# Each sequence passes all stages by itself, with every engine's order written out, and the mixer in plain fp32

## The chip, the cores and the metric

The kernel runs on the eight NeuronCores of one Trainium2 chip. The batch has 16 sequences of 128 rows of 256 channels; each core takes two sequences, and there is no exchange between cores. The metric is the device time of the slowest core, in microseconds (us). A core has five engines with queues of their own: TensorE (PE; its weight loads, PEld, overlap its products), VectorE (DVE), ScalarE (ACT), GpSimd (POOL), and SyncE (SP), which here only issues DMA transfers. Each engine runs its instructions in the order in which they are written and waits on semaphores.

## The reference, cut to what matters

A decoder layer in three sub-layers, each of the form x = layernorm(x + sublayer(x)):

```
mixer:   q, k, v = split(rms(x) @ w_qkv.T);  q, k = rms(q), rms(k);  w = exp(k)
         y = sigmoid(q) * cumsum(w * v) / (cumsum(w) + 1e-6)        # over the 128 rows
         u, g = split(y @ w_swiglu.T);   out = x + (u * silu(g)) @ w_out.T
attention: ln_out = ln(h);  q, k, v, qx = fp8_linear(ln_out, one scale vector each)
         kx, vx = split(ctx @ w_kv_x.T);  q, k, qx, kx normed per head (128 wide)
         16 query heads on 8 key heads, over the sequence itself and over ctx
         out = round_fp8(concat / smooth) @ wproj.T * scales
experts: top 2 of 8 by softmax(x @ Wr + br);  h1 = x @ W1 + b1 + low-rank part of the expert
         a = gelu(h1);  out = (weighted a) @ W2 + weighted b2 + low-rank part of the output
```

The mixer's feed-forward is 1024 wide (eight chunks of 128), and so is the expert layer's.

## The kernel before

Both sequences of a core pass each stage together. In the mixer and the expert layer the two sequences are the 256 columns of one product; in attention the work is 16 units (`UNITS`), eight groups of four query heads (`PHASES`: four of self-attention, four over ctx) times two sequences, with the two sequences in turn.

Weights come as 39 chunks of 128 x 1024 fp32 (`CHUNKS`), loaded by SP in that order into a ring of ten slots (`load_weights`, L292). For the mixer, for kx and vx, and for q, k, v the products run in the format fp32r: a value is split into a high and a low half (`split_high` on ACT, L316; `split_low` on POOL, L324, or `split_low_dve` on DVE, L332). Where both sides are split, a product becomes three (`three`); where the left side is already rounded to fp8 (`xq`), it becomes two (`project`, L557). The hidden rows of the mixer are split too (`hidt`, L887 and L1123). Scores, weighing, the output projection and the expert layer are plain fp32, and the profile records an fp32 product as two records, an fp32r product or a transpose as one.

The mixer: transposes, qkv products (L645), squares on ACT, roots on POOL, exponents, the running sums as one product with a triangle of ones (`cum`, L669), the quotient y, then per chunk gate and up (L686), silu, `hid`, and the product down (L698). Then the norm of both sequences, the transposed rows `("in",)` at L355, four scaled and fp8-rounded versions of them (`steps_of`, `round_off`, L1148 to L1176), and the projections.

Per unit: scores (L574), row maximum on DVE (L1203), exponent on ACT (L938), reciprocal, normalisation on POOL (`normalise`, L1048), transpose, copy on ACT (L945), weighing (L593), and the fp8 rounding of the result: scale, clip, step on DVE (L1212 to L1154), sum on POOL (`add_step`, L1054), difference on DVE (L1226), then the output projection (L604). Between the units stand the projections of later groups with their head norms: statistics on DVE (L443), root on POOL for both sequences at once (`head_root`, L464, 8 columns), application on DVE for the first sequence and on ACT for the second (L489, L500), transpose and a copy on ACT (L532).

The expert layer waits for the last unit: norm, transposes, router logits (L754), the low-rank input (L757), top-2 choice on DVE in small dependent steps, and per chunk `plain`, `base`, gelu, `change`, gelu, `down`, the weighted mix on POOL and DVE, `output` (L767 to L811).

What sets the order: each engine's block is a program of loops with lags (`for n in lagged`), the same pattern for every unit. Where PE would stand idle, `stay_busy` (L361) issues transposes into a spare bank.

Of the kernel before, what the change touches and what calls it, by code (L numbers as in the profile page):

```python
# [44 lines left out]
LEFT_OUT = -1e30  # L51

WIDTH = 1024
RAW_RING = 10
SPLIT_RING = 9

CHUNKS = ([("qkv", 0), ("qkv", 1), ("kx", 0), ("vx", 0), ("kx", 1), ("vx", 1), ("ug", 0), ("ug", 1), ("out", 0),
           ("ug", 2), ("ug", 3), ("out", 1), ("k", 0), ("q", 0), ("v", 0), ("k", 1), ("v", 1), ("q", 1), ("q", 2), ("q", 3)]
          + [c for a in range(4) for c in (("proj", a), ("q", a + 4))]
          + [("proj", a) for a in range(4, PHASES)]  # L60
          + [("low", 0), ("w1", 0), ("w1", 1), ("b1", 0), ("a2", 0), ("w2", 0), ("w2", 1)])
NUMBER = {c: n for n, c in enumerate(CHUNKS)}
FOLDED = ("q", "k", "v")
WHOLE = ("proj", "low", "w1", "b1", "a2", "w2")
SPLIT = [c for c in CHUNKS if c[0] not in WHOLE]
SPLIT_NUMBER = {c: n for n, c in enumerate(SPLIT)}

ON_VECTOR = {c for c in SPLIT if c[0] in FOLDED or c[0] in ("qkv", "vx") or c == ("ug", 0)}

LOW_AT = {c: sum((d in ON_VECTOR) == (c in ON_VECTOR) for d in SPLIT[:n + 1]) for n, c in enumerate(SPLIT)}  # L70
# [3 lines left out]
VARIANTS = {"k": 1, "q": 0, "v": 2, "qx": 3}  # L74
# [10 lines left out]
TURNS = [("x",), ("ctx",), ("y",), ("kx", 0, 0), ("kx", 0, 1), ("in",), ("kx", 1, 0), ("kx", 1, 1), ("k", 0, 0), ("q", 0, 0), ("k", 0, 1)]  # L85
for _n in range(UNITS + 1):
    if _n >= 1:
        TURNS.append(("p", _n - 1))
    if 1 <= _n <= SEQS:
        TURNS.append(("k", 1, _n - 1))  # L90
    if (_n + 1) // SEQS < PHASES:
        TURNS.append(("q", (_n + 1) // SEQS, (_n + 1) % SEQS))
TURNS += [("xt",), ("mask", 0), ("mask", 1), ("choice", 0), ("choice", 1)]
TURN = {e: n for n, e in enumerate(TURNS)}

PROJECTED = [(kind, c, t) for kind, c in ([("k", 0), ("q", 0), ("v", 0), ("k", 1), ("v", 1)] + [("q", a) for a in range(1, PHASES)])
             for t in range(SEQS)]
PROJ_RING = 3  # L100
PROJ_BANKS = [0, 1, 2, 3, 4, 5, 4, 5, 0, 1] + [(2 + j) % PROJ_RING for j in range(SEQS * (PHASES - 1))]

NORMS = [("k", 0), ("q", 0), ("k", 1)] + [("q", a) for a in range(1, PHASES)]
NORM = {c: n for n, c in enumerate(NORMS)}
QN_RING = 4
NORM_RING = 4


# [4 lines left out]


def three(left, right):

    return ((left[0], right[0]), (left[1], right[0]), (left[0], right[1]))


def build(nc, a, out):  # L120
    whole = ExitStack()
    with whole:
        def new(name, shape, dt=F32, stack=whole):
            return stack.enter_context(nc.sbuf_tensor(name, shape, dt))

        def pair(name, shape, stack=whole):
            return [new(name + h, shape, F32R, stack) for h in ("_high", "_low")]
# [9 lines left out]
        split = pair("split", [P, SPLIT_RING, WIDTH])  # L137
# [3 lines left out]
        half_neg = new("half_neg", [P, 2 * UNIT])  # L141
        recips = new("recips", [P, 4 * DC])
# [7 lines left out]
        ln_den = new("ln_den", [P, 2, SEQS])  # L150
        ln_rstd = new("ln_rstd", [P, 2, SEQS])
        head_stats = new("head_stats", [P, NORM_RING, SEQS, UNIT, 3])
        head_rstd = new("head_rstd", [P, 2, SEQS, UNIT])
        head_shift = new("head_shift", [P, 2, UNIT])
        kx_stats = new("kx_stats", [P, 2, SEQS, UNIT, 3])
        kx_rstd = new("kx_rstd", [P, 2, SEQS, UNIT])
# [152 lines left out]
        def split_high(act, *chunks):  # L309
            for c in chunks:  # L310
                n, s = NUMBER[c], SPLIT_NUMBER[c]
                wait_loaded(act, c)
                if s >= SPLIT_RING:
                    wait_used(act, *SPLIT[s - SPLIT_RING])
# [1108 lines left out]
```

## Time and profile before

| | |
|---|---|
| median of 3 runs | 230.05 us (229.57 to 232.21) |
| the profiled execution | 230.46 us |
| its span on the slowest core | 228.7 us (cores 225.0 to 228.7) |
| mean granted TensorE clock of the cores | 0.960 to 0.996 |
| busy: PE, DVE, ACT, POOL | 191.7, 155.6, 125.0, 108.2 us |
| read from HBM | 20.62 MB |

The profile is of one execution, and times in it are counted from the first instruction of the core. Busy time is what an engine spends in instructions; the ends of PE's records are modelled and overlap, so PE's pace is read from start to start. PEclk is the clock granted to PE as a share of 2.4 GHz. "Idle before" names what ended a wait.

### The profile page before, as it was taken

What the parts mean: (1) busy time and instruction counts of PE and PEld (TensorE: products, weight loads), DVE (VectorE), ACT (ScalarE), POOL (GpSimd) and SP (SyncE); (2) the same over time, 40 slices, a digit from 0 to 9 for tenths busy, and PEclk for the clock granted to TensorE, in tenths of its full rate; (3) what the DMA queues carried; (4) which work ended last, traced back from release to release, by engine and by line L of the source; (5) the groups of instructions that cost most, each with busy time, mean ns of one, the idle gap of its engine ahead of it and who ended that gap; (6) DMA issues with size and microseconds to landing.
All of it is one profiled execution on the core that took longest, in us unless ns stands there. A gap on an engine that the chain in (4) does not pass through costs nothing.

```text
span 228.7 us, 3366 instructions; the slowest of 8 cores (225.0 to 228.7 us)
## 1 busy us (share of the span) xinstructions
PE 191.7 (84%) x1073; PEld 163.0 (71%) x1073; DVE 155.6 (68%) x360; ACT 125.0 (55%) x328; POOL 108.2 (47%) x125
## 2 busy tenths in 40 slices
PE   0596899794978985988989899999987989899990
PEld 0484488794966775777979798888876877677770
DVE  0672495999489799789999996866459447322154
ACT  4566578688493849995947475756440034131200
POOL 3064466599707675647575757485440100212121
PEclk9999699998599998899999999999999999999997
DMA  6999925966020220200414031502000000000001
GB/s 167 285 317 355 337 81 156 332 213 196 29 92 0 92 71 25 92 1 3 130 55 128 14 128 56 187 1 92 0 4 0 0 0 3 0 0 0 0 3 46
DMA packets 6208, 21.09 MB, mean 92 GB/s; under 512 B 688, under 2 KB 816, under 8 KB 6192
## 3 DMA queue, kind: packets, MB, share of 16 engines
q1 hardware_dynamic: 6192, 20.89, 28.5%
q8 instruction: 9, 0.15, 0.3%
q14 instruction: 7, 0.06, 0.1%
HBM read 20.62 MB, written 0.26 MB: 91 GB/s over the span
## 4 chain that ended last, share of the span: by engine, by line
PE 26%; POOL 23%; issue 19%; DVE 13%; ACT 10%; DMA 5%; SPq 2%; POOLq 0%; DVEq 0%; ACTq 0%
POOL fsum L1054 7%; POOL head_rstd L464 7%; DMA raw<-in_vx 5%; POOL probs L1048 4%; PE region L767 4%; PE p_last L604 2%; PE region L698 2%; PE region L803 2%; DVE hidt_low L1123 2%; PE region L660 2%; PE region L686 2%; ACT probs L938 2%; PE turn L355 2%; PE cum L361 2%; DVE split_low L332 2%
## 5 line engine op out<-in xcount | busy, mean ns | idle before, releaser
L604 PE MATMUL p_last<-raw,catq 128*128 128x256 f32 x128 | 31.2, 386 | 4.6 <-DVE catq L1226 4.6
L1048 POOL TENSOR_TENSOR probs<-probs,precip 128x512 f32<-128x512 f32 x16 | 17.2, 1078 | 31.8 <-DVE precip L1207 31.8
L604 PEld LDWEIGHTS p_last<-raw,catq 128*128 128x128 f32 x128 | 23.1, 190 | 9.3 <-DVE catq L1226 6.8
L938 ACT ACTIVATE probs<-cum,negmax 128x128 f32<-128x128 f32 x64 | 22.6, 374 | 5.8 <-DVE negmax L1203 5.0
L324 POOL TENSOR_TENSOR split_low<-raw,split_high 128x1024 fp32r<-128x1024 f32 x7 | 17.8, 2552 | 16.4 <-ACT split_high L316 16.4
L332 DVE SCALAR_TENSOR_TENSOR split_low<-raw,fold,split_high 128x512 fp32r<-128x512 f32 x24 | 24.3, 1049 | 0.0
L945 ACT ACTIVATE pt<-turn 128x512 f32<-128x512 f32 x16 | 9.7, 604 | 24.7 <-PE turn L355 24.6
L1071 POOL TENSOR_TENSOR part<-act,weight 128x256 f32<-128x256 f32 x8 | 6.0, 754 | 29.7 <-ACT act L989 18.7
L557 PE MATMUL region<-split_high,xq 128*128 128x512 f32 x38 | 16.9, 444 | 2.8 <-DVE xq L1176 2.8
L1203 DVE TENSOR_REDUCE negmax<-cum 128x4 f32<-128x512 f32 x16 | 11.0, 687 | 11.9 <-PE cum L574 11.9
L464 POOL TENSOR_TENSOR head_rstd<-head_rstd,half_neg 128x8 f32<-128x8 f32 x10 | 17.1, 1711 | 0.8
L1054 POOL TENSOR_TENSOR fsum<-fy,fstep 128x512 f32<-128x512 bf16 x14 | 17.5, 1247 | 0.0
L316 ACT ACTIVATE split_high<-raw,fold 128x512 fp32r<-128x512 f32 x24 | 16.0, 729 | 0.0
L557 PE MATMUL region<-split_low,xq 128*128 128x512 f32 x38 | 15.5, 407 | 0.0
L316 ACT ACTIVATE split_high<-raw 128x1024 fp32r<-128x1024 f32 (+1 forms) x12 | 12.2, 1026 | 4.3 <-DMA raw<-in_qkv 1.8
L983 ACT ACTIVATE act<-region,vec 128x256 f32<-128x256 f32 x8 | 3.8, 474 | 18.4 <-PE region L803 17.3
L938 ACT ACTIVATION_READ_ACCUMULATOR probs<-cum,negmax 128x1 f32 x64 | 13.7, 214 | 0.0
L361 PE MATMUL cum<-ident 128*128 128x128 f32 x101 | 13.6, 284 | 0.0
L489 DVE TENSOR_SCALAR qn<-region,head_stats,head_rstd 128x128 f32<-128x128 f32 x36 | 12.3, 404 | 1.7 <-POOL head_shift L475 1.5
L1340 DVE TENSOR_TENSOR mixed<-act,cum 128x256 f32<-128x256 f32 x8 | 3.4, 421 | 14.8 <-PE cum L811 14.2
L443 DVE BATCH_NORM_STATS2 head_stats<-region 128x6 f32<-128x256 f32 x34 | 12.6, 416 | 0.8 <-PE region L557 0.8
L532 ACT ACTIVATE qt<-turn,vec 128x512 f32<-128x512 f32 x16 | 12.8, 801 | 0.0
(222 smaller groups left out, 538.7 us busy)
## 6 DMA issues: line engine op xcount, KB each, us to landing
raw<-in_q SPq DMA_DIRECT2D x8, 512.0 KB, 6.0
raw<-in_proj SPq DMA_DIRECT2D x8, 512.0 KB, 3.8
raw<-in_ug SPq DMA_DIRECT2D x4, 512.0 KB, 14.5
raw<-in_w SPq DMA_DIRECT2D x4, 512.0 KB, 4.1
raw<-in_kx SPq DMA_DIRECT2D x2, 512.0 KB, 9.1
raw<-in_vx SPq DMA_DIRECT2D x2, 512.0 KB, 10.7
raw<-in_out SPq DMA_DIRECT2D x2, 512.0 KB, 15.9
raw<-in_k SPq DMA_DIRECT2D x2, 512.0 KB, 12.9
```

The costliest lines, as they stand in the source:

```text
L316: last = act.activation(split[0][:, s % SPLIT_RING, cols], raw[:, n % RAW_RING, cols], ACT.Identity, scale=scale)
L324: pool.tensor_tensor(split[1][:, s % SPLIT_RING, cols], raw[:, n % RAW_RING, cols], split[0][:, s % SPLIT_RING, cols].bitcast(F32), ALU.su ...
L332: last = dve.scalar_tensor_tensor(split[1][:, s % SPLIT_RING, cols], raw[:, n % RAW_RING, cols], scale, split[0][:, s % SPLIT_RING, cols]. ...
L361: pe.transpose(cum[:, 0, 0:P], ident[:], ident[:])
L443: last = dve.bn_stats(stats[:, h:h + 2, :].rearrange("p h s -> p (h s)"), heads[:, h:h + 2, :].rearrange("p h d -> p d h"))
L464: return pool.tensor_tensor(rstd, rstd, half_neg[:], ALU.pow)
L532: act.activation(to, bank_of((kind, c, t)).rearrange("p (h t) -> p h t", h=UNIT), ACT.Identity, bias=lnv[:, 2 * ln + 1:2 * ln + 2], scale= ...
L557: mm = pe.matmul(bank_of_item(kind, c, t), left, right, start=k == 0, stop=k == len(parts) - 1)
L604: mm = pe.matmul(p_out[:, t, :], catq[:, n % 4, h, :], whole_weights("proj", a, slice(h * D, (h + 1) * D)), start=n == 0 and h == 0, stop= ...
L938: last = act.activation(probs[:, n % 2, h, :], p_score[:, h, :], ACT.Exp, bias=negmax[:, n % 2, h:h + 1], accum_out=psums[:, n % 2, h:h + 1])
L1048: pool.tensor_tensor(probs[:, n % 2], probs[:, n % 2], precip[:, n % 2, :].unsqueeze(2).to_broadcast([P, UNIT, P]), ALU.mult).then_inc(p_n ...
L1054: pool.tensor_tensor(csum[:, n % 2], cy[:, n % 2], cstep[:, n % 2], ALU.add).then_inc(cat_sum, 1)
```

## The change

- **One sequence at a time.** Every stage is written per sequence: products of 128 columns where there were 256, vector operations half as wide, twice as many. The attention units have a free order (`ORDER`): sequence 0 is ahead, sequence 1 follows, and both are mixed. The expert layer of sequence 0 begins before the attention of sequence 1 has ended. Each sequence is stored by itself.
- **The mixer, kx and vx in plain fp32.** No chunk of theirs is split, nor `hid`; only the twelve chunks of q, k and v are (`SPLIT`). x goes unnormed into the qkv product, and its rms factor is taken into account in the scales of k, q and v.
- **Norms per item.** Each of 24 items (q, k and now kx too) has its own root of four columns; the shift for ACT is one operation on DVE; who applies is given by a table.
- **POOL's low halves.** A low half of a scaled chunk on POOL is now two operations of 512 columns: scale the raw piece in place, then subtract.
- **The order.** No loops: each engine's block is a list of some 150 to 350 calls. The orders of loads, splits, projections, banks and transposes are tables to fit. The ring of raw chunks has 13 slots, the split ring 8. No `stay_busy` is left.

The core of the diff:

```diff
-RAW_RING = 10
-SPLIT_RING = 9
-
-CHUNKS = ([("qkv", 0), ("qkv", 1), ("kx", 0), ("vx", 0), ("kx", 1), ("vx", 1), ("ug", 0), ("ug", 1), ("out", 0),
+RAW_RING = 13
+SPLIT_RING = 8
+ORDER = [(0, 0), (1, 0), (2, 0), (0, 1), (3, 0), (1, 1), (4, 0), (5, 0), (2, 1), (3, 1), (6, 0), (7, 0), (4, 1), (5, 1), (6, 1), (7, 1)]
+CHUNKS = [("qkv", 0), ("qkv", 1), ("ug", 0), ("ug", 2), ("out", 0), ("kx", 0), ("ug", 3), ("k", 0), ("v", 0), ("k", 1), ("ug", 1),
...
-        def stay_busy(pe, count):
...
+                def gate_up(pe, g):
+                    t, k = divmod(g, FC)
+                    need(pe, "ug", k // 2)
+                    wait_taken(pe, ("y", t))
...
+                    wait(pe, hid_done, g - 1)
+                    for m in range(2):
                         for c in range(DC):
...
+                            mm = pe.matmul(p_gu[g % 2][:, m * P:(m + 1) * P], whole_weights("ug", k // 2, slice(at, at + P)),
+                                           yt[:, t, c, :], start=c == 0, stop=c == DC - 1, skip_group_check=True)
+                    mm.then_inc(gu_done, 1)
...
+                qkv_second(pe, 1)
+                project(pe, ("kx", 0, 0))
+                cumulate(pe, 0)
+                cumulate(pe, 1)
+                turn_y(pe, 0)
...
+                def split_low(pool, c, part):
+
+                    pool.wait_ge(high_done, SPLIT_NUMBER[c] + 1)
+                    low, rows, high, scale = piece_of(c, part)
+                    if scale is not None:
+                        pool_chain(pool, pool.tensor_scalar(rows, rows, scale, None, ALU.mult))
+                    pool.tensor_tensor(low, rows, high, ALU.subtract).then_inc(low_done["pool"], 1)
...
+                def head_root(pool, item):
+
+                    n = NORM[item]
+                    pool.wait_ge(stat_done, n + 1)
...
+                    pool_chain(pool, pool.tensor_scalar(rstd, head_stats[:, n % NORM_RING, :, 2], 1.0 / P, LN_EPS, ALU.mult, ALU.add))
+                    pool.tensor_tensor(rstd, rstd, half_neg[:, 0:UNIT], ALU.pow).then_inc(rooted, 1)
...
+                split_low(pool, ("q", 0), 0)
+                mixed_root_of(pool, 0)
```

How it moves instructions, at three places. First PE, at the end of the mixer, before:

```order
L698 MATMUL region<-split_low,hidt_high 128x256
L361 MATMUL cum<-ident 128x128 x4
L355 MATMUL turn<-ident,kt_cross 128x128 x4
L361 MATMUL cum<-ident 128x128 x4
L355 MATMUL turn<-ident,kt_cross 128x128 x4
L361 MATMUL cum<-ident 128x128 x10
L355 MATMUL turn<-ident,xn 128x128 x4
L355 MATMUL turn<-ident,kt_cross 128x128 x4
L361 MATMUL cum<-ident 128x128 x20
L557 MATMUL region<-split_high,xq 128x512
```

and PE at the same place now (L523 is `gate_up`, L535 `mix_down`, `xn` the normed rows of sequence 0, L551 the first projection):

```order
L535 MATMUL region<-raw,hid 128x256
L347 MATMUL turn<-ident,xn 128x128 x2
L523 MATMUL region<-yt,raw 128x128 x4
L535 MATMUL region<-raw,hid 128x256
L523 MATMUL region<-yt,raw 128x128 x4
L535 MATMUL region<-raw,hid 128x256
L523 MATMUL region<-yt,raw 128x128 x4
L535 MATMUL region<-raw,hid 128x256
L551 MATMUL p_last<-split_early_high,xq 128x512
```

Where fillers stood between the turn of the normed rows and the first projection, the mixer steps of sequence 1 stand now. Second POOL, ahead of the root of the mixer's norm (L1273, `mixed_root_of(0)`), the last pieces of low halves as they stand now:

```order
L1296 TENSOR_SCALAR raw<-raw,fold 128x512
L1297 TENSOR_TENSOR split_early_low<-raw,split_early_high 128x512
L1296 TENSOR_SCALAR raw<-raw,fold 128x512
L1297 TENSOR_TENSOR split_late_low<-raw,split_late_high 128x512
L1273 TENSOR_TENSOR ln_rstd<-ln_den,half_neg 128x2
L1296 TENSOR_SCALAR raw<-raw,fold 128x512
L1297 TENSOR_TENSOR split_late_low<-raw,split_late_high 128x512
L1279 TENSOR_TENSOR fsum<-fy,fstep 128x512
```

In all eight such pairs and two head roots stand ahead of that root, where before the context keys' normalisation stood. Third PE, from the last units into the router, before:

```order
L604 MATMUL p_last<-raw,catq 128x256 x8
L361 MATMUL cum<-ident 128x128 x28
L355 MATMUL turn<-ident,resid 128x128 x4
L361 MATMUL cum<-ident 128x128 x10
L754 MATMUL p_last<-raw,xt 128x8 x4
```

and now (L601 is `project_out`, L583 `weigh`, L617 and L620 `route`, L645 `plain`):

```order
L583 MATMUL cum<-pt,v_cross 128x256 x2
L601 MATMUL p_last<-raw,catq 128x256 x4
L347 MATMUL turn<-ident,resid 128x128 x2
L617 MATMUL turn<-raw,xt 128x8 x2
L620 MATMUL turn<-xt,raw 128x128 x2
L645 MATMUL region<-xt,raw 128x128 x2
L601 MATMUL p_last<-raw,catq 128x256 x4
L347 MATMUL turn<-ident,wide_mask 128x128
L645 MATMUL region<-xt,raw 128x128 x2
```

The router of sequence 0 now stands between the output projections of sequence 1.

## Rows read from the trace of the kernel before

**Rows 1.** The page's busy us, share of the span and instructions.

```profile
PE 191.7 (84%) x1073; PEld 163.0 (71%) x1073; DVE 155.6 (68%) x360; ACT 125.0 (55%) x328; POOL 108.2 (47%) x125
```

**Rows 2.** Windows: length, busy of each engine, PEclk, DMA share, GB/s.

```profile
35.00:82.70 47.70, 40.19 (x262) 36.37 (x263) 39.72 (x85) 35.40 (x67) 31.01 (x28) 0.93 0.43 133
100.00:160.00 60.00, 56.87 (x340) 50.32 (x340) 51.30 (x121) 39.62 (x137) 37.45 (x43) 1.00 0.22 76
```

**Rows 3.** PE's groups by form: busy us, mean ns, idle before; the fillers.

```profile
L361 PE MATMUL cum<-ident 128*128 128x128 f32 x101 | 13.6, 284 | 0.0
```

**Rows 4.** PE's timeline: start us, us, operation; the milestones.

```profile
23.83 3.42 PE L669 MATMUL cum<-w_wv,upto 128*128 128x512 f32 x4 [1.97 <-DVE w_wv L1108]
...
35.04 0.39 PE L686 MATMUL region<-xnt_high,split_high 128*128 128x256 f32 x1
35.26 0.28 PE L686 MATMUL region<-xnt_high,split_low 128*128 128x256 f32 x1
35.38 0.28 PE L686 MATMUL region<-xnt_low,split_high 128*128 128x256 f32 x1
...
63.24 0.60 PE L355 MATMUL turn<-ident,xn 128*128 128x128 f32 x4
...
82.71 1.05 PE L574 MATMUL cum<-kt_self,qt 128*128 128x128 f32 x8
...
221.59 1.03 PE L837 MATMUL cum<-raw,lora 128*128 128x256 f32 x4
```

**Rows 5.** PE's timeline in the steady state, from one pair of units to the next.

```profile
119.98 1.99 PE L604 MATMUL p_last<-raw,catq 128*128 128x256 f32 x8 [0.60 <-DVE catq L1226]
121.81 1.03 PE L593 MATMUL cum<-pt,v_self 128*128 128x256 f32 x4
122.68 1.05 PE L574 MATMUL cum<-kt_self,qt 128*128 128x128 f32 x8
123.57 0.60 PE L355 MATMUL turn<-ident,probs 128*128 128x128 f32 x4
123.92 0.48 PE L557 MATMUL region<-split_high,xq 128*128 128x512 f32 x1
...
124.94 0.60 PE L355 MATMUL turn<-ident,qn 128*128 128x128 f32 x4
125.37 1.89 PE L604 MATMUL p_last<-raw,catq 128*128 128x256 f32 x8
...
131.44 1.99 PE L604 MATMUL p_last<-raw,catq 128*128 128x256 f32 x8 [0.62 <-DVE catq L1226]
```

**Rows 6.** The chain that ended last: start us, us, what; its longest transfer.

```profile
5.05 12.41 DMA raw<-in_vx
```

**Rows 7.** DVE's timeline in the first 50 us.

```profile
12.12 2.38 DVE L1097 TENSOR_TENSOR in_gain<-recips,vec 128x8 f32<-128x8 f32 x1
...
28.01 3.35 DVE L1114 RECIPROCAL den<-den 128x512 f32<-128x512 f32 x1
...
39.04 1.93 DVE L1123 TENSOR_TENSOR hidt_low<-hid,hidt_high 128x256 fp32r<-128x256 f32 x1
...
49.10 0.40 DVE L1123 TENSOR_TENSOR hidt_low<-hid,hidt_high 128x256 fp32r<-128x256 f32 x1
```

**Rows 8.** ACT's groups by form: high halves of scaled chunks.

```profile
L316 ACT ACTIVATE split_high<-raw,fold 128x512 fp32r<-128x512 f32 x24 | 16.0, 729 | 0.0
```

**Rows 9.** POOL's groups by form: low halves, roots, and the operation ahead of them.

```profile
L324 POOL TENSOR_TENSOR split_low<-raw,split_high 128x1024 fp32r<-128x1024 f32 x7 | 17.8, 2552 | 16.4 <-ACT split_high L316 16.4
...
L464 POOL TENSOR_TENSOR head_rstd<-head_rstd,half_neg 128x8 f32<-128x8 f32 x10 | 17.1, 1711 | 0.8
...
L463 POOL TENSOR_SCALAR head_rstd<-head_stats 128x8 f32<-128x8 f32 x10 | 4.1, 408 | 1.2 <-DVE head_stats L443 0.6
...
L1017 POOL TENSOR_TENSOR ss_qk<-ss_qk,half_neg 128x4 f32<-128x4 f32 x1 | 1.0, 1015 | 0.1
```

**Rows 10.** POOL's timeline: the low half that runs beside DVE's eight columns.

```profile
12.09 2.38 POOL L324 TENSOR_TENSOR split_low<-raw,split_high 128x1024 fp32r<-128x1024 f32 x1 [6.21 <-ACT split_high L316]
```

More of the change, by code:

```diff
@@ new lines, in pieces, with wait_split @@
+        def pieces(kind, at):
+            if kind == "proj":
+                return [(slice(c * BANK, (c + 1) * BANK), None) for c in range(DC)]
+            variant = VARIANTS["qx" if kind == "q" and at >= PHASES // 2 else kind]
+            return [(slice(c * BANK, (c + 1) * BANK), fold[:, variant, c:c + 1]) for c in range(DC)]
+        def wait_split(eng, kind, at):
+            for by in ("dve", "pool"):
+                done = [n + 1 for n, piece in enumerate(LOWS[by]) if piece[:2] == (kind, at)]
+                if done:
+                    eng.wait_ge(low_done[by], done[-1])
@@ L745, in _, with turn_heads @@
-                stay_busy(pe, 28)
-                pe.wait_ge(ln_done, 3)
-                turns(pe, ("xt",), by_channel(resid))
-                stay_busy(pe, 10)
-                wait_taken(pe, ("xt",))
-                need(pe, "low", 0)
-                for t in range(SEQS):
+                        mm = pe.matmul(bank_of_item(item), left, right, start=k == 0, stop=k == len(parts) - 1)
+                    mm.then_inc(projected, 1)
+                def turn_heads(pe, item):
+                    wait_normed(pe, item)
+                    turns(pe, item, [qn[:, NORM[item] % QN_RING, h, :] for h in range(UNIT)])
@@ new lines, in route, with turn_mask @@
+                    for c in range(DC):
+                        mm = pe.matmul(turn[:, n % 2, 0:P], whole_weights("low", 0, slice(A1.start + c * P, A1.start + (c + 1) * P)),
+                                       xt[:, c, t * P:(t + 1) * P], start=c == 0, stop=c == DC - 1, skip_group_check=True)
+                    mm.then_inc(turned, 1)
+                def turn_mask(pe, k, t):
+                    pe.wait_ge(masks_done, 2 * t + k + 1)
+                    turns(pe, ("mask", t, k), [wide["mask"][:, t, k, :]])
@@ L1326, in _ @@
-                for k in range(2):
-                    step_on(dve.tensor_reduce(top[k][:], weighted[k][:], AX_X, ALU.add))
-                dve.wait_ge(step, steps[0])
-                for k in range(2):
-                    dve.tensor_copy(weight_rows[k][:], top[k][:].unsqueeze(2).to_broadcast([P, SEQS, P])).then_inc(rows_done, 1)
-                for k in range(2):
-                    spread("choice", k, weighted[k])
-                chain(dve.tensor_tensor(wsum[:], top[0][:], top[1][:], ALU.add))
```

2429 lines of the change are left out of this document (1523 added, 906 removed), and 10 rows, old and new, of tables (CHUNKS, PROJECTED, TURNS).

## The prediction

> **What bounds the kernel now.** I read the page's busy shares first [rows 1]: TensorE (PE) is busy 84% of 228.7 us, VectorE (DVE) 68%, ScalarE (ACT) 55%, GpSimd (POOL) 47%. No engine is full, so the next view is the stretches [rows 2]. From 100 to 160 us PE is close to full (56.87 of 60 us) at the 2.4 GHz level; from 35.0 to 82.7, the mixer's tail and the front of attention, it looks busy (40.19 of 47.7) at a mean granted clock of 0.93. Much of that, and of the router after 177, is not work: `stay_busy` issues 101 idle transposes, 13.6 us busy [rows 3], where PE would wait for one norm or one top-2 choice of both sequences. The timeline [rows 4] gives the milestones: the gate and up products start at 35.04, the normed rows are turned at 63.24, the first scores start at 82.71, the last product at 221.59. A wait of 1.97 us stands before 23.83, and after it PE is at 1.2 GHz: four records of 512 columns take 3.42 us.
>
> One steady pair of units [rows 5] goes from 119.98 to 131.44, 11.46 us. Starts give PE's price of each piece, an fp32 product being two records: output projection 1.8, weighing 0.87 (two products of 256 columns, so 0.435 each), scores 0.89 (four of 128, so 0.222 each), four transposes 0.35 to 0.43, a projection of four fp32r products of 512 columns 1.02 (0.255 each). That is 5.3 us of work a unit, 10.6 in 11.46: 93% of PE's rate. So attention is PE-bound with small holes; front and router are chains.
>
> **The change, and PE's work.** Counted by these starts (0.43 per record of 512 columns at full clock is half of the 0.855 of [rows 4]), the changed kernel has 192 transposes x 0.109 = 20.9; fp32 products of 128 columns, 64 gate/up, 64 scores, 100 in router and experts, 228 x 0.222 = 50.6; of 256 columns 134 x 0.435 = 58.3; of 512 columns 22 x 0.86 = 18.9; 96 fp32r x 0.255 = 24.5; eight router products 0.4. Sum **173.6 us**. Halving the width in the experts costs PE nothing by these prices (128 columns take half of 256). The mixer in fp32 costs it some: a gate and up step of both sequences was 12 fp32r products, 12 x 0.12 = 1.44 by the starts at 35.26 and 35.38, now 8 x 0.222 = 1.78; a context projection was 6 x 0.255, now 2 x 0.86; mixer and context together about +6 us. In return the splitting of eleven mixer chunks and of `hid` leaves ACT, DVE and POOL. The 101 fillers leave PE.
>
> **To the first gate product.** The first ten loads have the same sizes in the same order of issue. The chunk in the sixth slot landed at 17.46 [rows 6]; it now holds ("kx", 0), and PE's order has its projection ahead of both `cumulate`. PE is idle before it, as before 23.83, so four records of 512 at half clock: 17.5 + 3.4 = 20.9. Behind it on DVE stand the head statistics 0.8, the negation, `weigh_values` 0.4; then the sum on PE, denominator 0.4, reciprocal at half of 3.35 [rows 7], quotient 0.4, turn: 25.5. ACT meanwhile has one exponent, two chunk splits (two operations of 0.73 each [rows 8]) and a table load ahead of `keep_y`, which I count as 1.5 us more: 27. Gate and up start at **27** instead of 35.04.
>
> **To the first scores.** To `turn_in` of sequence 0 PE has 12 gate/up steps (10.7), 10 mix products (4.4), two head turns and one y turn (1.1), about 1.5 of first latency and 1.7 of half clock: 46.4. The chain behind it (scale, clip, steps, round off, project, statistics, root, apply, turn, keep) was 82.71 - 63.24 = 19.5 us for both sequences [rows 4]. With one sequence the scaling and rounding are half as wide, the roots and fixed costs are not: between 9.7 and 19.5, I take the middle, 14.6. First scores at **61**, instead of 82.71. Under this chain lie the last gate/up steps of sequence 1 and seven projections, which have to be done anyway.
>
> POOL can delay it: nine pieces of low halves, each now a TENSOR_SCALAR and a TENSOR_TENSOR of 512 columns, and two roots, of which eight pieces and both roots stand ahead of `mixed_root_of(0)`. The second operation is half of 2552 ns [rows 9], 1.28. The first has no row: at least the 408 ns of 8 columns, at most the half of 2552 of a two-input operation, 1.28. I take 0.8. From 23.7 (first high half) 8 x 2.1 + 2 x 1.4 gives 43.3, ahead of need; with 1.28, 47.2, about 2 us late. The root of 4 columns took 1015 ns against 1711 of 8 [rows 9], so 24 single roots cost POOL about 24 x 1.3 = 31 where 12 double ones cost 21 plus the shifts and the context normalisation, which moves to DVE and ACT. POOL's sum is some 125 us of 205: cover enough, if the order is right. By the Trainium skill (GPSIMD Engine Reference, Engine selection) a one-input operation runs at about line rate on GpSimd; by that the missing price would be near 0.5 us and POOL would be early everywhere.
>
> **After the first scores.** PE has done 42.3 us (qkv 5.2, two context projections 3.4, sums 1.7, gate/up 14.2, mix 7.0, seven projections 7.1, 34 transposes 3.7), so 131 are left. Counted in the same way (calls in the written order by the mean durations of their forms before), DVE has about 80 us in the same stretch up to the experts, ACT 80, POOL 77, against PE's 98: nothing else is full, but all are in order and written into one another. The router's and the last unit's chains, 20 us with little work before, now lie beside the other sequence's units and experts; only the last eight expert steps stand alone, and the experts ran with small holes before. I take the 93% of [rows 5] throughout: 131 / 0.93 = 141, PE ends at **202**.
>
> **The end.** From the start of the last products 221.59 plus their 0.9 to the span's end 228.7 are 6.2 us; one sequence saves about 1.1 (addition, statistics, apply at half width): 5.1. The store of sequence 0 is long gone. Span 207.1; the execution's own time is 1.8 above its span (230.46 to 228.7), and 0.4 above the median 230.05. Forecast **209 us**.
>
> **Rivals.**
> *Nearly full PE (0.20).* The written order fills even the 7%: chain at its lower end (scores at 56), 131 / 0.97 = 135, then 6.9 (the end and what lies outside the span): 198. For it: PE's work has two independent sources at every point. Against: fixed orders made from assumed durations meet real ones.
>
> *DVE and POOL in each other's way (0.20).* Beside POOL's low half of 2.38 us at 12.09 an eight-column product of DVE lasts 2.38 [rows 7, 10], and `hidt_low` of 256 columns 1.93 at 39.04 where it is 0.40 at 49.10. The change keeps POOL busy with 16 such pieces and lets DVE do 16 roundings, 32 expert parts and 8 pieces beside it. If each of about 50 after the first scores waits half of a POOL operation at 60% of the time, 50 x 0.33 = 17 us on DVE, half of it on PE's path, and the five pieces between the gate steps add 1.2 each, 6 us: 209 + 14 = 223. This is a mechanism of the trace; the Trainium skill (SBUF — State Buffer, two separate sides) states it as an exclusive lock on a shared port pair that a DVE operation with two SBUF inputs and a GpSimd operation hold for the whole instruction, and by that rule, the trace agrees, this case is the stronger the more POOL is used.
>
> *Clock falls at waits (0.09), the slower side.* The fillers kept PE at 2.4 GHz across waits. Without them a wait like that before 23.83, 2 us, is followed by about 3.4 us at half clock, 1.7 lost: 3.7 each. Ideal packing gives 61 + 131 + 6.9 = 199; from (230.5 - 199) / 3.7 = nine such waits after the first scores the change gains nothing, ten to twelve give 236 to 243. The places are the units, where PE stands in order at `turn_probs` or `project_out`. Against: at those places the waits were 0.6 us [rows 5] with the clock at 1.00 from 100 to 160 us [rows 2].
>
> *Only the front moves (0.04).* PE falls back to the 82% it had from 82.71 on with fillers left out (115 us of work in 139.8): 61 + 160 + 6.9 = 228, within 1%.
>
> **Numbers.** The main case has 0.47, with 204 to 215 as its own range. The range reaches from the nearly full case, 198, to the port case, 223; outside are the two last rivals and what lies under the first. About 1% is what a measurement of this kernel can tell from no change. Faster by over 1%: 0.88; within 1%: 0.04; slower: 0.08.
>
> **What would show it.** Gate products near 27 (PE's first L523 record), the first score record (L567) near 61, last PE record near 202, PE's busy time about 185 to 195 in 207. Wrong: the sixth load landing later than 17.5; DVE's roundings (512 columns, two inputs) longer than before in the mean; slices of PEclk below 9 after 70 us; POOL's new TENSOR_SCALAR over 1.3 us, or PE idle behind `mixed_root_of`; PE waits over 1 us for ACT or DVE inside the units. If PE's pieces of 128 columns start more than 0.13 us apart per record, the work sum is wrong.

## The result, and the profile after

The changed kernel takes 227.14 us (median of four executions, 226.87 to 227.73), the kernel before 230.56 beside it on the same chip (229.57 to 232.21): a ratio of 0.984, with a 95% interval of 0.980 to 0.989. The forecast was 209 us with a range of 198 to 223; the gain is 3.4 us where 21 were forecast. The profiled execution took 227.36 us, its slowest core 225.6. All medians here and below leave out executions in which the cores of one die took over 1% longer than those of the other at a lower clock, or which were over 1.5% above the fastest.

The page's busy times, where [rows 1] stood before:

```profile
PE 189.8 (84%) x1064; PEld 154.3 (68%) x1064; DVE 148.2 (66%) x416; ACT 122.0 (54%) x352; POOL 136.4 (60%) x161
```

POOL has 28 us more than in [rows 1], and 11 more than the forecast's 125. Of PE's 189.8 us nothing is filler now; before, 13.6 were [rows 3]. The windows of three stretches (length, then busy of PE, PEld, DVE, ACT, POOL, then PEclk, DMA share, GB/s), beside [rows 2]:

```profile
27.00:61.00 34.00, 26.25 (x168) 23.78 (x167) 20.25 (x48) 13.77 (x35) 27.24 (x22) 0.90 0.20 73
61.00:100.00 39.00, 33.18 (x171) 24.61 (x169) 29.40 (x80) 29.10 (x76) 29.75 (x35) 0.96 0.42 143
100.00:160.00 60.00, 54.57 (x297) 44.99 (x298) 43.36 (x104) 43.07 (x136) 44.54 (x47) 0.97 0.11 41
```

In the first stretch, where the forecast had PE full with the gate products and POOL early, POOL is the busiest engine. The two operations of its low half, by form (busy us, mean ns, idle before), where [rows 9] had one of 2552 ns for twice the width:

```profile
L1296 POOL TENSOR_SCALAR raw<-raw,fold 128x512 f32<-128x512 f32 x16 | 27.2, 1701 | 2.4 <-ACT split_early_high L319 2.4
L1297 POOL TENSOR_TENSOR split_early_low<-raw,split_early_high 128x512 fp32r<-128x512 f32 x11 | 14.8, 1342 | 0.9
```

The operation without a row before, for which the forecast had bounds of 0.41 and 1.28 and took 0.8, lasts 1.70 us in the mean. It has one input and is longer than the two-input one behind it. How that reaches PE is read from the chain of waits (start, length, what), which from 23.03 to 49.67 is POOL's own row; its last part:

```profile
43.16 1.55 POOL raw L1296
44.78 1.27 POOL split_early_low L1297
46.05 1.55 POOL raw L1296
47.68 1.26 POOL split_late_low L1297
48.94 0.70 POOL ln_rstd L1273
49.67 0.80 DVE xn L1516
50.51 0.69 PE turn L347 x2
```

`ln_rstd` L1273 is `mixed_root_of(0)`. DVE had its input ready at 43.3 (L1511 and L1512 at 43.05 and 43.12), just as POOL started two more pieces, and then waited for the root:

```profile
43.12 0.14 DVE L1512 TENSOR_SCALAR ln_den<-ln_mv 128x1 f32<-128x1 f32 x1
49.67 0.79 DVE L1516 TENSOR_SCALAR xn<-resid,ln_mv,ln_rstd 128x256 f32<-128x256 f32 x1 [6.20 <-POOL ln_rstd L1273]
```

PE's milestones in the timeline (start, length, in brackets the wait before), against [rows 4]:

```profile
26.23 0.94 PE L523 MATMUL region<-yt,raw 128*128 128x128 f32 x7
50.51 0.69 PE L347 MATMUL turn<-ident,xn 128*128 128x128 f32 x2 [6.05 <-DVE xn L1516]
68.68 1.13 PE L567 MATMUL cum<-kt_self,qt 128*128 128x128 f32 x8
73.89 3.51 PE L551 MATMUL region<-raw,ctxt 128*128 128x512 f32 x4 [3.64 <-DMA raw<-in_vx]
77.90 1.88 PE L551 MATMUL region<-raw,ctxt 128*128 128x512 f32 x4
101.50 0.66 PE L347 MATMUL turn<-ident,qn 128*128 128x128 f32 x4 [1.70 <-ACT qn L1018]
117.28 0.47 PE L551 MATMUL region<-split_early_high,xq 128*128 128x512 f32 x1 [2.60 <-POOL split_early_low L1297]
220.41 0.70 PE L689 MATMUL p_last<-raw,lora 128*128 128x256 f32 x2
```

The first gate product is at 26.2 (forecast 27), the normed rows at 50.5 (46.4), the first scores at 68.7 (61), the last product at 220.4 (about 201). So 7.7 us are lost up to the first scores and, with the last product's 0.7 counted, 11.4 after them (68.7 to 221.1 instead of 61 to 202); the end is 0.6 shorter than its 5.1, and 1.8 lie outside the span, as forecast. Three waits of 6.05, 3.64 and 2.60 us stand on PE's way, and behind each it runs at the lower of its two levels, 1.2 GHz: the same four records of 512 columns take 3.51 us at 73.89 and 1.88 at 77.90.

The clock is not equal on the eight cores, and the time is the slowest core's. In the four executions the cores' spans go from 218.9 to 226.0 us. In the profiled one the wait at the norm is 6.04 to 6.06 us on every core, but the first scores come at 65.5 to 71.6. Between the two PE waits 0.4 to 2.7 us ahead of the projection `("q", 2, 0)`, 0.81 on the core shown. The bank of that projection is free when ACT has read the heads of `("k", 0, 0)` in it (L1018), and in ACT's written list `split_high(("q", 3))` stands ahead of that. Its chunk takes a slot of the ring that the mixer's last products free; it was issued at 56.4 and landed at 61.2:

```profile
64.05 0.47 PE L551 MATMUL p_last<-split_late_high,xq 128*128 128x512 f32 x1 [0.81 <-issue]
```

```profile
61.23 1.33 ACT L319 ACTIVATE split_late_high<-raw,fold 128x512 fp32r<-128x512 f32 x2 [3.54 <-DMA raw<-in_q]
62.47 1.49 ACT L1018 ACTIVATE qn<-p_last,head_shift,head_rstd 128x128 f32<-128x128 f32 x4
```

On the eight cores ACT waits 3.1 to 5.4 us there. So the ring of loads is late already ahead of the first scores.

### The profile page after: what moved, and what is told of

It is laid out like the page before. It is cut to its first block, busy times and chain, and to the rows that moved or that the text cites. A ratio compares the mean times of both kernels' runs of the same rounds, so it can differ in the third digit from the quotient of the medians.

```text
span 225.6 us, 3724 instructions; the slowest of 8 cores (219.1 to 225.6 us)
## 1 busy us (share of the span) xinstructions
PE 189.8 (84%) x1064; PEld 154.3 (68%) x1064; DVE 148.2 (66%) x416; ACT 122.0 (54%) x352; POOL 136.4 (60%) x161
## 4 chain that ended last, share of the span: by engine, by line
PE 43%; POOL 27%; DMA 8%; issue 8%; DVE 7%; ACT 4%; SPq 1%; POOLq 0%; DVEq 0%; ACTq 0%
POOL raw L1296 10%; PE p_last L601 8%; POOL split_early_low L1297 7%; PE turn L347 5%; PE region L551 5%; PE cum L583 4%; POOL head_rstd L1289 4%; DMA raw<-in_vx 4%; PE region L486 3%; DMA ctx_in<-in_ctx 3%; PE cum L567 3%; PE region L645 2%; PE region L523 2%; POOL fsum L1307 2%; PE region L659 2%
## 5 line engine op out<-in xcount | busy, mean ns | idle before, releaser
L601 PE MATMUL p_last<-raw,catq 128*128 128x256 f32 x128 | 30.5, 381 | 0.6 <-DVE catq L1650 0.6
L1296 POOL TENSOR_SCALAR raw<-raw,fold 128x512 f32<-128x512 f32 x16 | 27.2, 1701 | 2.4 <-ACT split_early_high L319 2.4
L1289 POOL TENSOR_TENSOR head_rstd<-head_rstd,half_neg 128x4 f32<-128x4 f32 x24 | 24.9, 1036 | 2.0
L1307 POOL TENSOR_TENSOR fsum<-fy,fstep 128x512 f32<-128x512 bf16 x16 | 19.5, 1219 | 10.8 <-DVE fstep L1531 10.8
L601 PEld LDWEIGHTS p_last<-raw,catq 128*128 128x128 f32 x128 | 23.5, 190 | 3.8 <-DVE catq L1650 1.0
L1018 ACT ACTIVATE qn<-region,head_shift,head_rstd 128x128 f32<-128x128 f32 x44 | 16.6, 466 | 11.6 <-DVE head_shift L1581 11.6
L1323 POOL TENSOR_TENSOR part<-act,weight 128x128 f32<-128x128 f32 x16 | 7.7, 486 | 24.1 <-ACT act L1081 13.6
L523 PEld LDWEIGHTS region<-yt,raw 128*128 128x128 f32 x128 | 18.4, 212 | 1.6 <-issue 0.8
L523 PE MATMUL region<-yt,raw 128*128 128x128 f32 x128 | 18.8, 295 | 0.0
L347 PE MATMUL turn<-ident,qn 128*128 128x128 f32 x96 | 14.6, 280 | 3.4 <-DVE qn L1591 1.7
L551 PE MATMUL region<-raw,ctxt 128*128 128x512 f32 x24 | 13.0, 668 | 3.6 <-DMA raw<-in_vx 3.6
L551 PE MATMUL region<-split_early_high,xq 128*128 128x512 f32 x28 | 13.1, 466 | 3.3 <-POOL split_early_low L1297 2.6
L1297 POOL TENSOR_TENSOR split_early_low<-raw,split_early_high 128x512 fp32r<-128x512 f32 x11 | 14.8, 1342 | 0.9
L1650 DVE TENSOR_TENSOR catq<-fsum,fstep 128x512 fp32r<-128x512 f32 x16 | 11.9, 741 | 2.4 <-POOL fsum L1307 2.4
## 6 DMA issues: line engine op xcount, KB each, us to landing
raw<-in_out SPq DMA_DIRECT2D x2, 512.0 KB, 14.6
```

Of the source, the lines that this page charges most:

```text
L347: mm = pe.transpose(turn[:, n % 2, k * P:(k + 1) * P], block, ident[:])
L523: mm = pe.matmul(p_gu[g % 2][:, m * P:(m + 1) * P], whole_weights("ug", k // 2, slice(at, at + P)), yt[:, t, c, :], start=c == 0, stop=c = ...
L551: mm = pe.matmul(bank_of_item(item), left, right, start=k == 0, stop=k == len(parts) - 1)
L601: mm = pe.matmul(p_out[:, t, :], x, w, start=n == 0 and h == 0 and k == 0, stop=n == UNITS - 1 and h == UNIT - 1 and k == len(pairs) - 1, ...
L1018: done = act.activation(qn[:, NORM[item] % QN_RING, h, :], heads[:, h, :], ACT.Identity, bias=head_shift[:, n, h:h + 1], scale=head_rstd[: ...
L1289: pool.tensor_tensor(rstd, rstd, half_neg[:, 0:UNIT], ALU.pow).then_inc(rooted, 1)
```

## The experiments

All times below are medians; the kernel before, beside them on the same chip, took 230.9 to 231.5 us. To weigh reasons against each other I also replayed the written lists, with their semaphores, using the durations of the trace after; some expectations name this replay. It is an estimate from measured rows, not a measurement.

**e1, e2: POOL's operation away.**

```
 def split_low(pool, c, part):
-    if scale is not None:
-        pool_chain(pool, pool.tensor_scalar(rows, rows, scale, None, ALU.mult))      # e1: without this
     pool.tensor_tensor(low, rows, high, ALU.subtract)    # e2: tensor_scalar(low, rows, scale, None, ALU.mult) in its place
```

> The changed kernel without POOL's in-place scaling (TENSOR_SCALAR of 128x512, 16 of them, 27.2 us on POOL at 1.70 us each); the low halves on POOL are then the unscaled rows minus the high halves, so this part of the result is left out. Theory A (POOL's unpriced operation is the cause): the pieces ahead of the first mixer norm cost 1.27 instead of 2.9 us, so POOL no longer ends last there, the norm's wait of 6 us falls to under 1, the chain's 9.9% of POOL L1296 goes, and the time falls by 10 to 18 us, to 209 to 217. Theory B (the price is only part; the two-input operations of POOL still hold up DVE, PE's clock still falls after waits, and fixed orders keep the rest): the first scores come about 4 to 6 us earlier, and the end moves by about as much, 5 to 8 us, to 219 to 222. Theory C (PE's fixed order or DMA binds anyway): under 3 us.

> POOL's low-half piece as one TENSOR_SCALAR (rows times scale into the low half) without the subtraction behind it; the subtraction is left out. A piece costs POOL 1.57 us instead of 1.27 in e1. In the changed kernel's trace POOL's two-input operations of 128x512 held up every DVE operation with two SBUF inputs that started under them, its TENSOR_SCALAR held up hardly any of these. If only POOL's time counts, e2 is equal to e1 or up to 5 us slower (16 x 0.3). If the hold-ups of DVE count, e2 is faster than e1 by 1 to 5 us although POOL works longer.

e1 leaves out the scaling and e2 the subtraction, so neither computes the layer. e1 took 217.7 us (two executions, 216.8 and 218.7), e2 215.3 (ratio to before 0.932, 0.927 to 0.936). POOL fell to 110.9 and 116.6 us. So the operation is worth 9 us where it stands: more than theory B's 5 to 8, less than A's 10 to 18. PE's waits in e1 (total us, times, longest) show that another wait took over at once:

```profile
PE region L551 <- DMA raw<-in_vx: 4.5, 1, 4.5
PE turn L347 <- DMA resid<-in_x: 4.4, 1, 4.4
PE region L523 <- DVE hid L1499: 2.0, 1, 2.0
```

The 6 us at the norm are gone (turn of xn at 43.7, first scores at 62.9). e2 is 2.5 us faster than e1 although POOL works 5.7 us longer, as was expected if the hold-ups of DVE count: DVE's busy time is 146.1 in e1 and 142.7 in e2. But the spans of their best cores are nearly equal, 205.7 and 205.4, and in the profiled executions e1's slowest core had a mean clock of 0.964 against 0.992 for e2's. So the difference lies in the slower cores, with their waits and their clock, and whether the hold-ups by themselves cost time is not separated by this pair.

**e3, e4, e6: only the order, at two places.**

```
 # e3, POOL's list                          # e4, loads
+mixed_root_of(pool, 0)                     -... ("q", 3), ("q", 4), ("q", 5), ("proj", 1), ("proj", 2), ("vx", 0), ...
 split_low(pool, ("v", 0), 0)               +... ("q", 3), ("vx", 0), ("q", 5), ("proj", 1), ("proj", 2), ("q", 4), ...
 split_low(pool, ("q", 0), 0)
-mixed_root_of(pool, 0)                     # e6: both
```

> Only order: on POOL the mixer norm's root of sequence 0 stands ahead of two low-half pieces (the second half of v, first half of q0) instead of behind them. The rows of the changed kernel: the variance was ready at 43.2, the root ran at 48.9. The wait of 6.05 us before the turn of xn falls to about 2; if nothing else is late there, the first scores come 4 to 5 us earlier (64 instead of 68.7). Theory that POOL's lateness at this one place is what was lost: the whole gain stays, 222 to 223. Rival: the load of vx behind the gate products and POOL's row of pieces at 94 to 117 us take it back, under 1.5 us: 226 to 227.

> Only order of loads: vx of the first half takes the place of q4 in the row of loads (its slot was free since about 27 us), q4 comes four places later. In the changed kernel PE waited 3.64 us at 73.9 for this load (issued 63.7, landed 72.0) and ran four records of 512 columns at half clock behind it (3.5 instead of 1.7 us). If this wait is on the path: the time falls by 3 to 5 us, 222 to 224. If POOL's work is what bounds this stretch: under 1.5 us.

> Both orders of e3 and e4 together. e3 alone gave 223.9, e4 alone 226.6, against 227.1. If vx came to be the next wait once the norm is early, the two gain more than their sum, 3.8 us: 221 to 222. If POOL's row of pieces from 94 to 117 us is the next bound whatever stands ahead of it: 223 to 224, that is nothing over e3.

e3 took 223.8 us (ratio 0.969, 0.963 to 0.974): one line moved up two places gives 3.4 us, as much as the whole change. The turn of xn came at 44.3 and the first scores at 63.3, 5.4 earlier on the profiled core, of which 1.2 were given back up to the last product; the wait for vx stayed (3.9). That is short of the theory's 222 to 223, and far from the rival's 226 to 227. e4 took 226.6 (0.982, 0.977 to 0.987), within its rival's bound and not clear of the changed kernel. The wait for vx is gone, and the chunk behind it in the ring is late instead (timeline of PE, e4):

```profile
73.35 1.88 PE L551 MATMUL region<-raw,ctxt 128*128 128x512 f32 x4
78.09 1.98 PE L551 MATMUL region<-raw,ctxt 128*128 128x512 f32 x4 [2.20 <-DMA raw<-in_kx]
```

e6 took 222.7 (0.966, 0.960 to 0.971), 4.5 under the changed kernel where e3 and e4 alone give 3.4 and 0.6; that lies between its two expectations and decides neither.

**e5: the clock held by fillers.**

```
+for _ in range(48):
+    pe.transpose(cum[:, 0, 0:P], ident[:], ident[:])
 turn_in(pe, 0)
```

> 48 idle transposes (5.2 us at 0.109 each) on PE ahead of the turn of xn of sequence 0, into a bank that nobody reads then; nothing else. They lie inside the wait of 6.05 us, so they delay nothing. In the changed kernel PE ran at half clock from 49.7 to 56.5 us behind this wait: eight gate products took 1.9 us a step instead of about 1. Theory that the falling clock costs: this stretch goes, the first scores come 2 to 3.4 us earlier, and the time falls by 1 to 3.5 us, 224 to 226. Rival (the half clock lies beside ACT's and DVE's chain, which sets the pace there): first scores and time within 1 us of 227.1.

225.4 us (0.975, 0.970 to 0.980), 1.7 less. The windows of 12 us behind the turn, of the changed kernel and of e5 (columns as above):

```profile
50.00:62.00 12.00, 11.49 (x55) 10.22 (x56) 9.43 (x23) 4.50 (x13) 5.82 (x7) 0.73 0.36 131
```

```profile
49.00:61.00 12.00, 10.11 (x60) 8.50 (x60) 10.81 (x28) 3.81 (x12) 7.23 (x9) 1.00 0.46 127
```

PE does more records in less busy time, then waits 3.02 us ahead of the projection `("q", 2, 0)` (0.81 in the changed kernel): the first scores were not earlier on this core (69.8), and over the eight cores their median moved by 0.8 us (68.0 to 67.2). So the time fell as the theory said and not by its way, and the half clock at that place costs some 2 us at most.

**e7: every list reordered, nothing else.** No operation changes its engine, and the loads keep their order. Of some 780 calls in the four lists about two thirds stand at another place, by some two places in the mean; POOL's move by four at most. Its first part:

```
 head_root(pool, ("kx", 0, 0))
-split_low(pool, ("k", 0), 1)
 split_low(pool, ("k", 0), 0)
-split_low(pool, ("k", 1), 0)
-head_root(pool, ("kx", 0, 1))
+split_low(pool, ("k", 0), 1)
 split_low(pool, ("k", 1), 1)
+head_root(pool, ("kx", 0, 1))
 split_low(pool, ("q", 1), 0)
 split_low(pool, ("q", 0), 1)
+split_low(pool, ("k", 1), 0)
+mixed_root_of(pool, 0)
 split_low(pool, ("v", 0), 0)
 split_low(pool, ("q", 0), 0)
-mixed_root_of(pool, 0)
...
```

> The changed kernel with every operation on the same engine, the same loads in the same order, and only the order within each engine's written list worked out again, this time from the durations that the changed kernel's trace shows (TENSOR_SCALAR 1.57 us, POOL's two-input operations holding up DVE's, a chunk's landing, half clock after a wait of PE of about 2 us). A replay of the lists with these durations, which puts the changed kernel at 226 and put e1 to e4 at 219.8, 216.0, 222.8 and 223.4 (measured 218.7, 215.3, 223.9, 226.6), puts this one at 204 to 206. Theory (the loss against the forecast is one of order: the lists were right for durations that the chip does not have): 203 to 208. Rival (POOL's work and the hold-ups of DVE cost what they cost in any order): not below 217, since e1, which removed 27 us of POOL's work, got to 218.7.

215.7 us (ratio 0.933, 0.927 to 0.939): 11.4 under the changed kernel with the same work. The theory's 203 to 208 was too low, in part by prices that the replay left out (named in what was expected of e11); the rival's bound of 217 is passed, by 1.3 us. Its page, and POOL's row ahead of the norm:

```profile
PE 187.9 (88%) x1064; PEld 151.5 (71%) x1064; DVE 143.0 (67%) x416; ACT 121.4 (57%) x352; POOL 134.6 (63%) x161
```

```profile
41.08 1.74 POOL L1296 TENSOR_TENSOR split_early_low<-raw,split_early_high 128x512 fp32r<-128x512 f32 x1
43.76 0.73 POOL L1272 TENSOR_TENSOR ln_rstd<-ln_den,half_neg 128x2 f32<-128x2 f32 x1 [0.93 <-DVE ln_den L1511]
44.48 1.57 POOL L1295 TENSOR_SCALAR raw<-raw,fold 128x512 f32<-128x512 f32 x1
```

POOL works 134.6 us here and 136.4 in the changed kernel, but now it waits for the norm, not the norm for it. DVE is busy 5.2 us less with the same 416 instructions: less of its time goes into hold-ups under operations of POOL. Taking the shortest record of each kind as undisturbed, they come to 13.5 us here and 20.6 in the changed kernel. PE's longest wait after the first gate product is 1.6 us.

**e8: pieces to DVE, with orders to match.**

> As e7, and besides some operations change engine: 21 of the 24 low-half pieces are now DVE's single operation (0.74 us undisturbed in the changed kernel, against POOL's 1.57 + 1.27), four of the sixteen sums of the rounding and a few copies and normalisations change sides as well, and chunks are loaded in another order. POOL loses 13 pieces, 37 us, and 4 sums; DVE gains 13 x 0.74 and 4 x 0.68, 12 us. The replay gives 198 to 199.5. Theory (POOL's price is worth a further gain once the order fits): 197 to 202, 4 to 7 us under e7. Rival (PE's work and its end bind in both, only slack is moved): within 2 us of e7.

212.8 us (0.918, 0.912 to 0.924), 2.9 under e7; between the two expectations. So order alone is worth 11 us, and the lighter POOL, the other moves and the other order of loads together some 3 more once the order fits; they are not separated.

**e9, e10: pieces to DVE in the old order.** e9 moves `split_low(("q", 5), 0)` from POOL's list to DVE's; e10 moves ("k", 1, 1), ("k", 0, 1) and ("q", 3, 0) too.

> One low-half piece (the first half of q5) moved from POOL (1.57 + 1.27 us, at 107.4 to 110.3 us in the changed kernel) to DVE (one operation, 0.74 undisturbed), behind the statistics of q2 of sequence 1; everything else as in the changed kernel. POOL ran without a pause from 87 to 117 us and PE then waited 2.60 us at 117.28 for a low half and ran at half clock behind that. If POOL's row is the path there, 2.8 us less on it give 2.8 to 5 us (with the half clock): 222 to 224.5. If DVE (the other side) is as late as POOL: within 1 us of 227.1.

> Four of POOL's sixteen pieces (second halves of k1 and k0, first halves of q3 and q5) on DVE, two of them ahead of the mixer norm, all orders otherwise as in the changed kernel. POOL loses 11.4 us of work, DVE gains 3 to 5. The replay gives 10.8 us less than for the changed kernel. Theory (the split of this one kind of work between POOL and DVE, set for a cheap operation, is what held the kernel up): 216 to 219. Rival (the new orders of e7 are needed, the pieces alone only move the wait to DVE): above 222.

e9 took 226.7 and 224.8 us (ratio 0.977, 0.970 to 0.984). PE's wait at 117 for POOL is gone, the 6.1 us at xn stay, and the gain of 1.4 us is less than the theory's and not clear of noise. On the profiled core PE waits 3.34 us at 140.5 instead, for the low half of q7, whose load was late. e10 took 219.4 us, between its two expectations, but this is a single execution and others took up to 223.6, so its gain is known only to some 4 us. What can spread it so is seen in the cores of the first (span, mean granted clock):

```profile
core 3: 211.8 us, clock 0.996
core 4: 217.6 us, clock 0.982
core 6: 210.8 us, clock 0.995
core 7: 216.3 us, clock 0.976
```

The wait at xn is 2.81 us on core 4. Behind the first scores PE is at full clock on all eight cores, and they need the same time up to the last product within 1.1 us. They differ ahead: before the projection `("q", 2, 0)` PE waits 1.0 to 5.1 us, on the whole the longer the later the chunk of q3 lands (52.2 to 57.7). Cores 4 and 6:

```profile
61.64 0.48 PE L550 MATMUL p_last<-split_late_high,xq 128*128 128x512 f32 x1 [4.11 <-issue]
```

```profile
57.28 0.47 PE L550 MATMUL p_last<-split_late_high,xq 128*128 128x512 f32 x1 [1.19 <-issue]
```

Between the turn and the first scores three cores stay at full clock and end at 211 to 213, five fall to 1.2 GHz for a part and end at 214 to 218. The slowest of eight is the time.

**e11, e12: the lists worked out once more.** Against e8, 21 pieces on DVE as there; on POOL ("q", 2, 1), ("v", 1, 1), ("q", 5, 0). The order of loads is again another: k0, k1, v0, q1, q0, q2, v1, q3, kx1, vx1, q7, vx0, with the mixer's last two chunks between them. e12 has 16 transposes ahead of `turn_y(pe, 0)` besides.

> As e8, the lists worked out once more, now with what the traces of e7 and e8 showed besides (the qkv products at 0.6 us a record of 512 columns, 0.05 to 0.09 us more at a change of kind on PE, half clock behind the wait of 2.1 us before the turn of y). The replay with these prices puts e8's span at 206.5 (208 to 212 measured by core) and this one's at 201.4 to 203. Theory that order and split are still worth something: 207 to 211, against 212.8 of e8. Rival (what is left is PE's own work and the clock): 212 to 214.

> e11 with 16 idle transposes (1.7 us) ahead of the turn of y of sequence 0, inside PE's wait of 2.1 us there. In e8 seven of eight cores ran at half clock for a stretch that began at 23 to 25.5 us, right behind this wait; the one core without it took 205.7 us, the others 207.3 to 211.9. If the clock stays up: all cores at a mean clock of 0.99 or more apart from the end, and 1.5 to 2 us less than e11. If the half clock there lies beside DVE's reciprocal and costs nothing: within 0.7 us of e11.

e11 took 209.2 us (208.5 to 209.9; ratio 0.905, 0.898 to 0.911), 17.9 under the changed kernel and 3.6 under e8. Its page and PE's waits:

```profile
PE 184.8 (89%) x1064; PEld 150.1 (72%) x1064; DVE 151.0 (73%) x439; ACT 116.6 (56%) x347; POOL 93.8 (45%) x131
```

```profile
PE turn L346 <- DMA ctx_in<-in_ctx: 4.2, 1, 4.2
PE turn L346 <- DMA resid<-in_x: 3.9, 1, 3.9
PE p_last L550 <- ACT qn L1017: 1.5, 1, 1.5
PE turn L346 <- DVE y L1454: 1.5, 1, 1.5
```

All eight cores lie between 205.3 and 207.5 us, at 0.986 to 0.999. The number of PE records is that of the changed kernel, 1064. e12 took 208.8 (0.903, 0.892 to 0.913): within its rival's 0.7 us of e11, although no core falls there now and four did in e11; so the clock behind the wait for y costs nothing that can be told from noise. e11 and e12 are the fastest versions and beat both kernels.

## Why the prediction was wrong, step by step

- **PE's work, 173.6 us: right.** At the forecast's prices the 1064 records of the changed kernel make 174.1. By their own medians from start to start, the records from the first scores on make 132.9 us where the forecast had 131. The price of 0.222 for two records of 128 columns holds in the gate steps and the experts.
- **The first gate product at 27: right,** 26.2. The sixth load landed at 16.8 where the forecast had 17.5. The first product of kx started at 18.1, behind the qkv products and not behind that load, but took 1.88 us at the upper level of the clock and not 3.4, so two small errors cancel.
- **POOL's unpriced operation: wrong, outside its bounds.** Bounds 0.41 to 1.28, value 0.8, measured 1.70 in the mean of 16, 1.56 where nothing disturbs it. The upper bound was drawn from the reasoning that one input cannot cost more than two; no row showed that. By that bound the root was "about 2 us late", at 47.2 (its terms add up to 47.0); it ran at 48.9 where the forecast had 43.3. The Trainium skill (GPSIMD Engine Reference, Engine selection) has one-input operations at about line rate and two-input ones at about half of VectorE; this trace disagrees for the in-place scaling by a column of scalars, 1.56 us against 1.27 for the subtraction, and the trace decides. POOL's sum was 136 instead of 125 us, of which these 16 operations are 14.
- **To the first scores: 7.7 us short.** 4.1 of them up to the turn of xn, the POOL step. From there to the first scores the forecast took 14.6, the middle of 9.7 and 19.5, and 18.2 were measured, 16.7 to 21.5 over the eight cores, with PE at a mean clock of 0.73 in the first 12 us; e5 shows that the clock is the smaller part, and ACT's wait for the chunk of q lies in this stretch, which the forecast had as a chain without loads. In e11, with the same work on PE but other lists, the turn is at 42.3 and the first scores at 60.4, again 18.1 apart. There the forecast's 61 comes out by luck: a turn 4.1 us too late and a chain 3.5 too short cancel.
- **After the first scores, 93% of PE's rate: wrong, the larger miss.** 131 us of work took 152.4, a rate of 86%; PE was idle for 12 us of them. The 93% came from a steady pair of units in a loop [rows 5]; it was carried over, with lists made from assumed durations, to a stretch in which nothing is steady: the norm of sequence 1, 23 projections and the loads for them. What stood there: the load of vx behind the chunk whose slot the last gate step holds (3.64 us), a head's norm on ACT (1.70), POOL's unbroken row from 87 to 117 (2.60), and the late load of q7, as the chain has it (start, length, what):

```profile
134.56 3.39 DMA raw<-in_q
...
138.61 0.72 ACT split_early_high L319
...
139.42 2.29 POOL raw L1296
...
141.80 1.26 POOL split_early_low L1297
143.06 1.13 POOL fsum L1307
```

  The ring was looked at up to the sixth load and no further. That the other engines would keep up had been argued from sums per engine (80, 80, 77 against 98 us), which say nothing on an order. The rate itself was within reach: e7, with only the lists reordered, did this stretch at 90%, and e11 at 92% (142.6 us, idle for 6).
- **"Cover enough, if the order is right"** was the condition on which it all stood, and it was never checked against a rival of its own. e7 is that check: the same work reordered gives 11.4 us, and with other sides for the pieces e11 reaches 209.2, with the turn of xn, the first scores and the last product at 42.3, 60.4 and 202.3 where the forecast had 46.4, 61 and 201. So the forecast's PE work can be done in the forecast's time, but not with the changed kernel's lists; and with its split between POOL and DVE the best that was measured is e7's 215.7. That e11's 209.2 meets the forecast of 209 does not make the forecast right: POOL works 94 us there and not 125.
- **The rivals.** DVE and POOL in each other's way was given 223. The mechanism is there, but hardly larger than before: taking each form's shortest record as undisturbed, DVE lost 20.6 us to it on the profiled core after the change and 17.0 before. It wants a narrower rule too, below. "Clock falls at waits" was made to decide from nine waits after the first scores; on the profiled core there were three over 1 us (3.64, 1.70, 2.60), two of them with a fall behind. They gave back less than the 3.7 us assumed for each when they were removed: e4 took away the first and gained 0.6, as the next load was late. That one core of eight suffices was not in it. "Only the front moves" gave 228, near the result, from the wrong cause: PE's rate did not fall back to 82%, it was 86, and the first scores were late.
- **The signs** named ahead were the right places: POOL's operation over 1.3 us, PE idle behind `mixed_root_of`, slices of PEclk below 9 after 70 us, DVE's roundings longer in the mean, waits over 1 us inside the units. All of these came true; only the sixth load was in time.

Of the 18.1 us between the profiled cores of the changed kernel and e11, 8.3 lie ahead of the first scores and 9.8 between them and the last product, where PE is idle 6.1 us less and its mean clock is 1.00 instead of 0.98. What stays open is the cause behind the shorter waits: how much is the fitted order as such, how much fewer hold-ups on DVE (8.0 us in e11 by the reckoning above) and how much POOL's price. e1 and e2 were to separate the second and did not.

## What to carry to other kernels

A kernel whose order is written out is a bet on durations. An operation without a row in the trace deserves a wide upper bound, above its two-input neighbour too, and where a norm or a root stands behind such operations in one list, count the list up to it, piece by piece, and ask who waits: moving one call by two places gave here as much as rewriting the kernel. A rate read from a steady loop was reached elsewhere only when the order had been fitted to measured durations; before you carry it over, walk the ring of loads and each in-order list to its first late item, and work the lists out again from the first trace before judging the idea.

## What the runs showed of the hardware

- POOL's TENSOR_SCALAR of 128x512 fp32 in place with a scalar per partition takes 1.56 us undisturbed, its two-input subtraction 1.27, a multiplication with a broadcast operand 1.04. DVE does scaling and subtraction as one operation in 0.74.
- Which operations of POOL hold up DVE's: counted over all eight cores of the changed kernel, the two-input head shift (L1581, 0.13 us alone) was delayed to the other's end in 16 of 16 cases when it started under the normalisation and in 16 of 16 under the sum L1307. When it started under a root (16 cases) or the TENSOR_SCALAR (21) it never lasted over 0.23 us. Two lines of the timeline, of POOL and of DVE:

```profile
92.98 1.04 POOL L1301 TENSOR_TENSOR probs<-probs,precip 128x512 f32<-128x512 f32 x1
```

```profile
93.15 0.90 DVE L1581 SCALAR_TENSOR_TENSOR head_shift<-head_stats,head_rstd 128x4 f32<-128x4 f32 x1
```

  DVE's operation of 0.13 us ends when POOL's does. The Trainium skill (SBUF — State Buffer, two separate sides) tells of one lock on the port pair of both engines, taken by DVE's operations with two SBUF inputs and by GpSimd's. For POOL's two-input operations the trace agrees; for its narrow roots and the one-input scaling it does not where DVE has two inputs. DVE's one-input operation of 128x256 at the norm (L1516, 0.41 us alone) lasts 0.79 in 8 of 8 cases in which it starts under the one-input scaling.
- The same wait is not followed by the lower clock on every core: in the profiled execution of the changed kernel PE's clock fell behind the wait of 6.05 us on all eight cores, and behind the one of 2.60 us on five.
- With the same instructions the span of a core in one execution differed by 7 us (210.8 to 217.6 in e10), by when a load landed (a wait of 1.0 to 5.1 us on PE) and by the granted clock up to the first scores (1.00 to 0.77).
